# A four-layer image kernel: the second layer's tiles pipelined with tanh alone, powers in longer chunks, the third layer's weights split in compact form

### Which function is being tuned?

```python
# layer 1
out1 = jnp.mean(x, axis=(2, 3), keepdims=True)
out3 = jnp.max(x, axis=(2, 3), keepdims=True)
out2 = conv1x1(x, Wc, bc)
out4 = conv1x1(x, W1, b1)
wh_weight = jax.nn.sigmoid(jnp.tanh(conv1x1(out2 / (out1 + EPS), W2, b2)))
gray_weight = jax.nn.sigmoid(jnp.tanh(conv1x1(out4 / (out3 + EPS), W3, b3)))
out = conv1x1(x * (1.0 + wh_weight + gray_weight), W4, b4)
# layer 2, wins = the 9 shifted windows of the padded x
pw = wins[..., None] ** jnp.arange(6)
P = jnp.einsum('pbchwi,fcpi->fpbchw', pw, A)
Q = 1.0 + jnp.abs(jnp.einsum('pbchwi,fcpi->fpbchw', pw[..., 1:5], Bc))
out = jnp.sum(P / Q, axis=(1, 3))
```

### What does the change do?

Layer 1: `sigmoid(y)` becomes `tanh(y/2)` with the factors moved into the sum (4.0 + both) and the last matrix (x 0.5); tiles are normalised one by one, the last matmul of a tile follows the first ones of the next, and the statistics of the next norm are taken tile by tile. The normalisation behind them is split between VectorE (80 rows) and ScalarE (48), in the same block. `powers` has 21 chunks of 800 columns (the last shorter), squares on ScalarE, and one store for all five powers of a piece. The weights come in compact form (21 rows, laid out on 128 partitions), are split ahead of the sums of layer 1, stored, and read back into `wst` during `powers`. Layer 2 clears its input buffer by thirds on VectorE and issues its loads behind each third, ahead of the edge stores.

```diff
@@ layer1 @@
+                    sp.dma_start(rest2[:], raw2).then_inc(raw_in, 16)
...
+                    sp.wait_ge(parts_made, 3)
+                    for m in range(3):
+                        flat = pieces[m].rearrange("r n -> (r n)").rearrange("(p n) -> p n", p=P)
+                        sp.dma_start(flat, part2[:, m, :]).then_inc(stored, 16)
...
+                    dve.wait_ge(raw_in, 16)
+                    for m in range(3):
+                        v.tensor_copy(part2[:, m, :], rest2[:]).then_inc(parts_made, 1)
+                        if m < 2:
+                            dve.wait_ge(parts_made, m + 1)
+                            link(v.tensor_tensor(rest2[:], rest2[:], part2[:, m, :], ALU.subtract))
...
+                    normalised(0)
+                    normalised(1)
                     dve.wait_ge(fold_made, 1)
-                    v.tensor_scalar(G[:], X[:], norm.rstd[:], norm.shift[:], ALU.mult, ALU.add).then_inc(g_ready, 1)
-                    with dve.Fori(0, NT // 2) as it:
...
+                    for t in range(NT + 2):
+                        if t >= 2:
+                            dve.wait_ge(out_made, t - 1)
+                            v.scalar_tensor_tensor(tile(X, t - 2), ops[:].rearrange("p a n -> p (a n)"), vecs[:, 4:5], tile(X, t - 2),
+                                                   ALU.add, ALU.add).then_inc(out_done, 1)
+                        if 1 <= t <= NT:
+                            j = (t - 1) % 2
+                            dve.wait_ge(gates_ready, t)
+                            v.scalar_tensor_tensor(gate[:, j, 0, :], gate[:, j, 0, :], 4.0, gate[:, j, 1, :],
                                                    ALU.add, ALU.add).then_inc(sum_done, 1)
+                            dve.wait_ge(sum_done, t)
+                            v.tensor_tensor(gate[:, j, 0, :], gate[:, j, 0, :], tile(G, t - 1), ALU.mult).then_inc(mix_ready, 1)
+                        if t + 2 < NT:
+                            normalised(t + 2)
+                        if t >= 2:
+                            dve.wait_ge(out_done, t - 1)
+                            for q in range(2):
+                                at = (t - 2) * TILE + q * HALF
+                                last = v.bn_stats(norm2.stats[:, 2 * (t - 2) + q, :], X[:, at:at + HALF])
...
-                            s.activation(gate[:, j, :, :], gate[:, j, :, :], ACT.Sigmoid).then_inc(gates_ready, 1)
+                        s.activation(gate[:, k % 2, :, :], gate[:, k % 2, :, :], ACT.Tanh, scale=0.5).then_inc(gates_ready, 1)
@@ powers @@
-    CH = SUB
+    CH = 800
+    ORDER = (0, 1, 3, 2, 4)
...
+                for k, (at, n) in enumerate(chunks):
+                    for m, (t, ready) in enumerate(((hi, hi_ready), (mid, mid_ready), (lo, lo_ready))):
+                        sp.wait_ge(ready, (k + 1) * DEG)
+                        sp.dma_start(lines[m, :, :, :, at:at + n], t[:, k % BUF, :, 0:n]).then_inc(stored[k % BUF], 16)
+                    if k == 1:
...
-                            for i in range(DEG):
-                                sp.dma_start(lines[part, i, :, :, bass.ds(k * CH, CH)], t[:, u, i, :]).then_inc(stored[u], 16)
...
+                for k, (at, n) in enumerate(chunks):
+                    if k >= 1:
+                        lows(k - 1)
+                    if k >= 2:
+                        dve.wait_ge(lo_ready, (k - 1) * DEG)
+                    for j, (to, of) in enumerate(((2, 1), (4, 3))):
+                        dve.wait_ge(even_ready, 2 * k + j + 1)
+                        v.tensor_tensor(power(k, to), power(k, of), power(k, 0), ALU.mult).then_inc(odd_ready, 1)
+                    dve.wait_ge(odd_ready, 2 * k + 2)
+                    for j, i in enumerate(ORDER):
+                        dve.wait_ge(hi_ready, k * DEG + j + 1)
+                        v.tensor_tensor(power(k, i), power(k, i), hi[:, k % BUF, i, 0:n], ALU.subtract).then_inc(rest_ready, 1)
+                lows(len(chunks) - 1)
@@ layer2 @@
-                        link(v.tensor_copy(part[:], raw[:, k, :]))
...
-                sp.wait_ge(cleared, 5)
...
                 for g in range(SLOTS):
+                    sp.wait_ge(mv_cleared, g + 1)
                     load_supertile(g, g)
+                sp.wait_ge(cleared, 3)
...
-                g.memset(mv[:], 1.0).then_inc(cleared, 1)
...
+                for u in range(SLOTS):
+                    v.memset(mv[:, u], 1.0).then_inc(mv_cleared, 1)
```

More of the change, by code:

```diff
@@ L40 @@
 KROWS = len(X_PARTS) * CG * DEG + 3
+WCOLS = (NCG * (len(AROUND) // 2) + NCG) * 128
+RAW2 = (CG * DEG + 1) * 2 * WCOLS // 128
 assert KROWS <= P
@@ L97, in vector_part, with close @@
             last = v.bn_stats(self.stats[:, k, :], x(k, n))
+        self.close(dve, link, last)
+    def close(self, dve, link, last):
+        v = self.nc.vector
         link(last)
@@ L717, in layer1 @@
     LOADS = 8
+    HALF = TILE // 2
+    DVE_ROWS = 80
     with ExitStack() as ctx:
@@ L728, in sb1, with sem @@
                 return ctx1.enter_context(nc.sbuf_tensor(name, shape, dt))
+            def sem(name):
+                return ctx1.enter_context(nc.semaphore(name))
             norm = Norm(nc, ctx1, "n1")
-            G = sb1("l1_g", [P, HW])
+            norm2 = Norm(nc, ctx1, "n2", norm.sums)
+            G = GP[:, 0:HW]
+            X = sb1("l1_x", [P, HW])
+            rest2 = sb1("l1_rest2", [P, RAW2])
+            part2 = sb1("l1_part2", [P, 3, RAW2], BF16)
             mats = sb1("l1_mats", [P, 5, P])
@@ L760, in layer1, with tile @@
             out_done = sem("l1_out_done")
+            norm2_ready = sem("l1_norm2_ready")
+            padded = sem("l1_padded")
             stored = sem("l1_stored")
+            def tile(t, k):
+                return t[:, k * TILE:(k + 1) * TILE]
             with nc.Block() as block:
@@ L802, in _ @@
                     norm.vector_part(dve, link, chunk, chunk_in)
+                    v.memset(norm2.eps[:], GN_EPS)
                     link(v.reduce_max(top[:, 0:1], X[:], AX.X))
@@ new lines, in _, with normalised @@
+                    link(v.tensor_scalar(mats[:, 4, :], mats[:, 4, :], 0.5, None, ALU.mult))
+                    def normalised(k):
+                        v.tensor_scalar(tile(G, k), tile(X, k), norm.rstd[:], norm.shift[:], ALU.mult, ALU.add).then_inc(g_ready, 1)
+                    normalised(0)
+                    normalised(1)
+                    dve.wait_ge(fold_made, 1)
+                    link(v.tensor_copy(fold[:], fps[:, :, 0:P]))
+                    v.tensor_tensor(bias[:], fps[:, :, P], vecs[:, 2:4], ALU.add).then_inc(fold_ready, 1)
@@ new lines, in _ @@
+                    norm2.close(dve, link, last)
+                    dve.sem_inc(norm2_ready, 1)
+                    rows, image = image_rows(GP), X[:].rearrange("p (h w) -> p h w", w=W)
+                    v.tensor_scalar(rows[:, 0:DVE_ROWS], image[:, 0:DVE_ROWS], norm2.rstd[:], norm2.shift[:],
+                                    ALU.mult, ALU.add).then_inc(padded, 1)
+                @block.gpsimd
+                def _(pool):
+                    pool.wait_ge(norm2_ready, 1)
+                    g = nc.gpsimd
+                    g.memset(GP[:, 0:PW], 0.0).then_inc(padded, 1)
+                    g.memset(GP[:, PW:PW + H * PW].rearrange("p (h w) -> p h w", w=PW)[:, :, 0:1], 0.0).then_inc(padded, 1)
+                    g.memset(GP[:, PW + H * PW:IMG], 0.0).then_inc(padded, 1)
@@ L840, in _ @@
                     last.then_inc(fold_made, 1)
[L841 to L844, removed]
+                    pe.wait_ge(fold_ready, 1)
+                    for k in range(NT + 1):
+                        if k < NT:
+                            pe.wait_ge(g_ready, k + 1)
                             for m in range(2):
-                                pe.wait_ge(tanh_done, it * 4 + j * 2 + m + 2)
+                                if k >= 1:
+                                    pe.wait_ge(tanh_done, 2 * (k - 1) + m + 1)
                                 for q in range(2):
-                                    last = t.matmul(gps[:, m, q, :], fold[:, m, :], G[:, bass.ds(at + q * 512, 512)],
+                                    last = t.matmul(gps[:, m, q, :], fold[:, m, :], tile(G, k)[:, q * 512:(q + 1) * 512],
                                                     start=True, stop=True)
                                 last.then_inc(pre_made, 1)
-                            pe.wait_ge(mix_ready, it * 2 + j + 1 + 2)
+                        if k >= 1:
+                            pe.wait_ge(mix_ready, k)
+                            if k >= 2:
+                                pe.wait_ge(out_done, k - 1)
                             for q in range(2):
-                                last = t.matmul(ops[:, q, :], mats[:, 4, :], mix[:, j, q * 512:(q + 1) * 512],
+                                last = t.matmul(ops[:, q, :], mats[:, 4, :], gate[:, (k - 1) % 2, 0, q * 512:(q + 1) * 512],
```

(156 more changed lines are left out.)

87 lines of the change are left out of this document (22 added, 65 removed).

### What does the profiler show before the change?

The page is one execution under the profiler, slowest core; times in us unless marked ns, Lnnn a source line. Parts: engine busy times, 40 slices in busy tenths (PEclk is TensorE's granted clock), DMA queues, the critical chain, the costliest instruction groups (busy, mean ns, idle before and its releaser), DMA issues. The chain is left out here.

```text
span 10284.7 us, 144635 instructions
## 1 busy us (share of the span) xinstructions
PE 8186.0 (80%) x35038; PEld 2752.6 (27%) x35038; DVE 7852.2 (76%) x9543; ACT 7509.9 (73%) x8405; POOL 6206.5 (60%) x3353
## 2 busy tenths in 40 slices
PE   6999999999999992201888888888888888883688
PEld 2333333333333330100222222222222222220233
DVE  6777777777777764564888888888888888885777
ACT  4666666666676661342989889889899898893777
POOL 3555555555555540002888888888888888883111
PEclk9999999999999996655999999999999999996899
DMA  2000000000000001153223322333223322334555
GB/s 84 11 11 13 11 13 12 11 13 11 11 13 11 13 3 76 66 151 96 54 62 66 67 57 60 67 67 64 57 62 67 67 61 55 66 66 117 142 133 117
DMA packets 284547, 565.48 MB, mean 55 GB/s; under 512 B 75120, under 2 KB 205904, under 8 KB 270172
## 3 DMA queue, kind: packets, MB, share of 16 engines
q1 hardware_dynamic: 247858, 536.71, 22.0%
q0 software_dynamic: 35744, 17.87, 1.0%
HBM read 367.98 MB, written 186.07 MB: 54 GB/s over the span
## 5 line engine op out<-in xcount | busy, mean ns | idle before, releaser
L1190 POOL TENSOR_TENSOR l_a<-l_a 128x1018 f32<-128x1018 f32 x2116 | 3922.4, 1885 | 592.6 <-ACT l_a L1351 580.2
L1313 DVE TENSOR_TENSOR l_r<-l_pps,l_a 128x509 f32<-128x509 f32 x4232 | 2641.9, 680 | 645.5 <-PE l_pps L1203 645.4
L1351 ACT ACTIVATE l_a<-l_a 128x2036 f32<-128x2036 f32 x1193 | 2270.0, 1903 | 125.6 <-DVE l_a L1319 99.9
L1203 PE MATMUL l_qps<-l_mv,l_wst 123*128 123x509 bf16 x4246 | 1317.8, 393 | 887.0 <-DMA l_mv<-pw 568.0
L1344 ACT ACTIVATE l_a<-l_qps 128x1018 f32<-128x1018 f32 x1592 | 1592.3, 1019 | 466.3 <-PE l_qps L1203 459.1
L592 POOL TENSOR_TENSOR a_pr<-a_pr 128x768 f32<-128x768 f32 x384 | 896.7, 2335 | 808.0 <-DVE a_pr L530 792.2
L1203 PE MATMUL l_pps<-l_mv,l_wst 123*128 123x509 bf16 x4232 | 1344.7, 389 | 8.2 <-DVE l_r L1313 2.7
L668 ACT ACTIVATE a_g<-a_fps 128x512 f32<-128x512 f32 x1152 | 645.8, 596 | 753.9 <-PE a_fps L412 629.9
L1256 PE MATMUL l_aux<-l_r,l_sums 128*32 128x509 f32 x8448 | 1130.3, 607 | 52.8 <-DVE l_o L1297 31.9
L1319 DVE TENSOR_SCALAR l_a<-l_qps 128x1018 int32<-128x1018 int32 x796 | 961.1, 1207 | 61.7 <-PE l_qps L1203 61.7
L530 DVE TENSOR_TENSOR a_pr<-a_qkv,a_at 128x768 f32<-128x768 f32 x576 | 854.9, 1536 | 2.2
(11 more groups left out here) (178 smaller groups left out, 12078.9 us busy)
## 6 DMA issues: line engine op xcount, KB each, us to landing
l_mv<-pw SPq DMA_DIRECT2D x1608, 79.5 KB
l_gx<-g SPq DMA_DIRECT2D x66, 1040.0 KB
planes<-l_s SPq DMA_DIRECT2D x67, 1018.0 KB, 4.6
l_sh<-planes SPq DMA_DIRECT2D x536, 127.2 KB, 7.0
a_xt<-g SPq DMA_DIRECT2D x192, 160.0 KB, 3.3
pw<-pw_hi SPq DMA_DIRECT2D x165, 127.2 KB
pw<-pw_mid SPq DMA_DIRECT2D x165, 127.2 KB
pw<-pw_lo SPq DMA_DIRECT2D x165, 127.2 KB
```

The lines of the kernel that those rows point to most:

```text
L1190: g.tensor_tensor(a, a, a, ALU.mult).then_inc(sq_p, 1)
L1203: return t.matmul(out, wst[:, k, n * P:(n + 1) * P], x[:, n // NPP, cols], start=True, stop=True)
L1313: v.tensor_tensor(to, pps[:, (2 * m + h) % P_BANKS, 0:SUB], pair_of(A, m)[:, h, :], ALU.mult).then_inc(mul_done, 1)
L1351: s_.activation(a, a, ACT.Abs_reciprocal_sqrt, bias=1.0).then_inc(root_done, GROUP)
```

### What were the times without the change?

| | us |
|---|---|
| median of 3 runs (10277.63 to 10299.62) | 10285.6 |
| profiled execution, its time / its span | 10286.62 / 10284.7 |
| first sum of layer 1 starts | 3902.35 |
| whole normalisation of layer 1 (L816) starts, takes | 3994.95, 8.81 |
| last sum of layer 1 (L828) starts | 4254.12 |
| statistics of the second norm start | 4262.15 |
| its normalisation (L934) starts, takes | 4285.51, 8.81 |
| last piece computed | 4696.3 |
| weights: load issued, split starts, last operation starts | 4728.43, 4762.64, 4799.63 |
| memset of the input buffers of layer 2, takes | 4803.35, 20.46 |
| first load for layer 2 issued | 4836.83 |
| first matmul of layer 2 | 4852.83 |

### What was predicted before the run?

Only the part from the first layer's end to the third's first matmul changes: tiles bound by a serial chain, powers by stores. Savings 110 + 8 + 20 + 144 + 73 + 33 = 388 us give 9,898 us, between 9,845 and 9,985.

### What happened to the run time?

Change in run time: -3.5%.

The changed kernel took 9923.0 us (median of 4 runs, 9900.5 to 9935.08) against 10281.61 us before: a ratio of 0.9647, 95% interval 0.9633 to 0.9661, or 358.6 us less. The prediction was 9,898 us in a range of 9,845 to 9,985 us. The two profiled spans, 10284.7 and 9919.7 us, differ by 365.0 us.

| stretch | before, us | after, us | difference | predicted |
|---|---|---|---|---|
| start to the copy of the folded matrices (L814, L853) | 3994.4 | 4000.8 | +6.3 | 0 |
| to the end of the last tile's sum (L828, L858) | 261.0 | 104.0 | -157.0 | -118 |
| to VectorE's first power | 39.3 | 12.8 | -26.5 | -20 |
| powers, until all is stored and the block ends | 433.8 | 375.3 | -58.4 | -144 |
| loading and splitting the weights | 73.2 | 0 | -73.2 | -73 |

What follows compares the result with a forecast made beforehand.

Steps and rivals of the forecast that it cites:

- the powers: Powers stage of layer 1: about 434 us before, likeliest 290 us after, paced by the stores; gives 144 us.
- the tiles: Second layer's tile loop: serial 15.7 us a tile becomes 8.5 us, giving 110 us; starting ahead of the normalisation gives 8.
- the weights: Loading and splitting by the engines from 4728 to 4801 us, before the third layer, falls away: 73 us.
- the rate of the stores: Powers' stores: 40,320 longer packets, from 107 ns a packet and engine, about half busy: up to 320 us; 245 GB/s needed.
- The small terms: Around tiles and powers: the weights 73 us, the normalisation 20 us, the start of layer 2 33 us.
- The normalisation: Between tiles and powers: the statistics pass and a part of the second normalisation are saved, 20 us.
- the start of layer 2: Third layer's start: 51 us, 20 us of it one memset ahead of all loads, falls to some 18 us; 33 us.
- The way to the other side: Powers' stores: five times the descriptors, over 13 us each, 63 stores, powers 820 us, kernel about 10,290 us; chance slower 0.02.

### Why was the prediction right, and where a step of it was wrong?

The forecast was 9,898 us and 388 us less; measured were 9923.0 us and 358.6 us less, inside the range. The direction and the list of what is saved were right; two terms were mis-sized, one each way, and partly cancelled: the powers gave 85.6 us less than forecast, the tiles 39.0 us more.

- **Main cause.** Of the 341.3 us that the changed part got shorter, 157.0 us are the tiles of the second layer, and most of it is the broken chain: with the last matmul of a tile put back ahead of the next tile's first ones, and all else kept, the kernel took 10031.59 us against a ratio-scaled 9,903 us (0.9647 x 10265.64), the stretch of the tiles 221.5 us against 104.0 us, and a tile 13.65 us against 5.75 us. So 117.5 of the 157.0 us are the broken chain. The other large terms are the weights, 73.2 us, and the stores of the powers, 58.4 us.
- **Tiles: the forecast of 118 us (8.5 us a tile) was too small.** It set the pace between VectorE's sum of about 6.1 us and TensorE's sums at either clock. Measured was VectorE's sum alone, 5.75 us with 0.16 us of waiting in it. Pipelined, TensorE is busy 89% of the time and was granted 0.99 of its clock (0.77 before, 0.74 with the tiles in series), so its 5.1 us of work a tile fit below VectorE's. The chain was costly twice: by its waits, and by the lower clock of an engine that waits.
- **Tanh alone** is nearly worthless here. With the sigmoid kept in the pipelined loop the stretch took 108.1 us against 104.0 us. The whole unrolled loop needed two table loads of 1.28 us; the kernel before, whose loop body holds two tiles, needed 16, of which only those ahead of the sigmoid, one in two tiles, stood in the chain. The Trainium skill, ScalarE: Activation LUTs, section Table sets: the hidden batching unit, says that the set of the sigmoid also holds tanh, and the trace agrees: tanh ran behind the sigmoid without a load.
- **Powers: the forecast of 144 us was wrong; measured were 58.4 us.** The step that failed is the rate of the stores. The prediction took the 107 ns a packet and engine of the kernel before, about half of them busy, as the packets' own pace, got up to 320 us for 40,320 longer packets, and called 290 us the likeliest. The sum does not come out: if the busy half grows with the length (57%), a packet takes 138 ns and the stores 347 us, and 290 us has no working. The premise did not hold either, as 107 ns were the pace of the issuing (0.86 us for 128 rows). With the queue full, 640 runs of 1,018 bytes took 3.97 us and 640 of 1,600 bytes 5.69 us, which is 99 and 142 ns a packet and engine: 43% more time for 57% longer runs, and a rate of 165 and 181 GB/s. The arithmetic was faster than forecast: with only one of three pieces stored VectorE took 10.95 us a chunk for the 12 to 12.5 us forecast, the stage 240.4 us instead of 384.1 us, and the kernel 9773.32 us. So 143.7 us of waiting for stores are still in the changed kernel.
- **What the 58.4 us came from.** Chunks of 509 columns with one store a piece gave back 33.9 us of the stage: that is the longer runs. The rest, some 24 us, goes with the number of stores and their loop. The kernel before issued 495 stores of 128 rows one after another, 0.86 us each, 426.1 us in all, and the issue itself was as short as into a free queue (0.61 to 0.62 us at the median, at most 0.81 us): by this reading of the trace it was bound by issuing. The same chunks in 99 stores of an unrolled loop took 395.4 us, bound by the transfers. At 800 columns the number no longer matters: 15 stores a chunk in place of 3 gave back 2.9 us, since an issue is then hidden behind the transfer. How much of the 24 us the unrolling alone would give is open.
- **The small terms held.** The weights, 73 us forecast and 73.2 us measured, fell away from their place: they are loaded and split where VectorE waited anyway, and read back during the powers, 8.3 us of issuing there. The normalisation gave 26.5 us for 20, the start of layer 2 26.2 us for 33; one third of the memset still took 6.84 us ahead of the first load.
- **What is luck in it.** The terms of the changed part came to 341.3 us, not 388. Another 30.1 us in the profiled pair come from behind it, where nearly nothing changed, and 6.3 us were lost ahead of it. Both are spread from one execution to the next. Six further executions, with small changes most of which lie ahead of it, took 5,378 to 5,436 us from the first matmul of the third layer to the end, where the pair took 5,431.9 and 5,401.8 us; of the 30.1 us, 17.5 us lie in layer 3, between its first and its last load (693.9 and 676.4 us, 649.8 to 697.7 us over all executions of the changed code). The 341.3 us alone would have given about 9,944 us, also inside the range.
- **The way to the other side.** The prediction named stores of 640 rows of over 13 us each, 820 us for the powers, and put the kernel at 10,290 us for it; by its own terms (820 us in place of 290) that is about 10,430 us. It did not come: a store of 640 rows took 5.69 us.

The Trainium skill, DMA: Bandwidth & Descriptors, section Bandwidth, has the rule to batch transfers to 1 MiB for three quarters of the peak or more. The page measured it on loads. By that rule a store of 1,000 KB, just under this size, should have been near it; the traces disagree, with 181 GB/s, against 364 GB/s for loads of 1,024 KB in runs of 8,192 bytes. With the queue full, what decides here is the length and the place of the single run of bytes, not the size of the transfer: five stores of 200 KB went at 180 GB/s too.

### What carries over to other kernels?

When a stage's work is halved, look for what it waited for before, and whether that was the issuing of transfers or the transfers themselves. The issues tell: if each is as short as into a free queue (0.61 us here) and the issuing engine never pauses, the number of transfers and the loop around them set the pace, and merging them can help. If each is long (5.6 us here), the queue is full: merging transfers gives nothing, while longer runs and starts at 256-byte boundaries did here. The rate has to be measured for the length and the place of each contiguous run, not for the size of the transfer.

For a chain over several engines, try moving the last step of one tile behind the first of the next before touching any function: here the pace fell from 13.65 us to 5.75 us a tile, VectorE's own sum, and TensorE was granted 0.99 of its clock instead of 0.74. The change of function was worth 4.1 us in one pair of traces.

### What did the runs show of the hardware that was not expected?

- A store of 640 runs took 0.61 us to issue into a free queue and 5.6 us into a full one, so a long issue shows a slow drain and not a dear descriptor.
- 495 stores of 128 rows in a loop were issued at 0.86 us each, 0.61 us of it the issue itself, and that held runs of 1,018 bytes at 151 GB/s, where a full queue drained them at 165 GB/s.
- With the queue full the DMA share was 0.55 at 165 GB/s and 0.53 at 181 and at 201 GB/s: a share near a half was already the limit of these stores.
- Starts at 256-byte boundaries raised the rate from 181 to 201 GB/s with runs that were 4% shorter.
